# Every second state's product with C moves from VectorE to GpSimd in a fused gated block with a selective scan

### Which function is being tuned?

```python
x = x + tanh(g_xattn[0]) * cross_attention(layernorm(x), ctx)       # four batches of 256 x 256
x = x + tanh(g_ffn[0])   * gated_ffn(layernorm(x))                  # 704 hidden columns, per token
x = x + tanh(g_xattn[1]) * scan(ctx, z=layernorm(x))                # below
x = x + tanh(g_ffn[1])   * expert_lookup(layernorm(x))              # top-8 of 128 x 2 keys, 2048 experts

def step(state, xs):                     # the scan, per channel e (256) and state n (16)
    d_t, B_t, C_t, u_t = xs
    dA = exp(d_t[..., None] * A)
    state = state * dA + (d_t * u_t)[..., None] * B_t[:, None, :]
    y_t = einsum('ben,bn->be', state, C_t)
    return state, y_t
y = (y + D[None, :, None] * u) * silu(z)
```

### What was edited?

States with an even number (counted over both halves, 16 of 32) are "kept": their scan reads the decay in PSUM and writes its result to SBUF (`hk`, four slots of two blocks, in a part of the arena that is not otherwise used in this stage). GpSimd multiplies a kept state with C in place, both blocks in one 128x1024 instruction, ahead of the dBu of four states later. VectorE multiplies the odd states as before. The bank of a kept unit goes back to ScalarE when its scan has ended. TensorE adds a kept state as a pair of units, behind the first unit of the following state. The work of the other stages is unchanged; waits for all of y wait for both counters.

```diff
+KEPT = 4
+        hk = arena[:, 0:4 * T].rearrange("p (s c t) -> p s c t", s=KEPT, c=NC)
+        def kept(g):
+            return g % 2 == 0
+        def nth(g):
+            return g // 2
+        def product_done(engine, g):
+            if kept(g):
+                engine.wait_ge(hk_ready, nth(g) + 1)
+            else:
+                engine.wait_ge(hc_ready, nth(g) * NC + NC)
 # GpSimd
+            def times_c(g):
+                slot, mine = g % STATES, hk[:, nth(g) % KEPT]
+                pool.wait_ge(c_loaded[slot], 16 * (g // STATES + 1))
+                pool.wait_ge(scanned, g * NC + NC)
+                pool.tensor_tensor(mine, mine, cbc[:, slot, :].unsqueeze(1).to_broadcast([P, NC, HT]), ALU.mult)\
+                    .then_inc(hk_ready, 1)
...
+                    if kept(b * NPB + n):
+                        times_c(b * NPB + n)
                     if b * NPB + n + STATES < 2 * DS:
                         times_b(b * NPB + n + STATES)
 # ScalarE, decay
-                    act.wait_ge(hc_ready, g - BANKS + 1)
+                    was = g - BANKS
+                    if kept(was // NC):
+                        act.wait_ge(scanned, was + 1)
+                    else:
+                        act.wait_ge(hc_ready, nth(was // NC) * NC + was % NC + 1)
 # VectorE, scan
-                dve.tensor_tensor_scan(h_ps[:, g % BANKS, :], h_ps[:, g % BANKS, :], dBu[:, g // NC % STATES, g % NC, :], 0.0,
+                if kept(g // NC):
+                    n = nth(g // NC)
+                    if n >= KEPT:
+                        dve.wait_ge(y_kept, n - KEPT + 1)
+                    h = hk[:, n % KEPT, g % NC, :]
+                else:
+                    h = h_ps[:, g % BANKS, :]
+                dve.tensor_tensor_scan(h, h_ps[:, g % BANKS, :], dBu[:, g // NC % STATES, g % NC, :], 0.0,
                                        ALU.mult, ALU.add).then_inc(scanned, 1)
...
-                    times_c(b, k)
+                    if not kept(k // NC):
+                        times_c(b, k)
 # TensorE
+            def add_kept(b, pair):
+                n = b * NPB // 2 + pair
+                pe.wait_ge(hk_ready, n + 1)
+                add_unit(hk[:, n % KEPT, 0, :], 0, None)
+                add_unit(hk[:, n % KEPT, 1, :], 1, y_kept)
...
-                add_y(b, 0)
                 gate_up(b, 2)
-                add_y(b, 1)
+                add_y(b, 2)
                 gate_up(b, 3)
-                add_y(b, 2)
+                add_kept(b, 0)
...
-                for k in range(12, UNITS):
-                    add_y(b, k)
+                add_y(b, 14)
+                add_kept(b, 3)
+                add_y(b, 15)
```

More of the change, by code:

```diff
@@ L179, in build @@
             "da_ready", "dbu_ready", "scanned", "hc_ready", "y_added"))
+        hk_ready, y_kept = sem("hk_ready"), sem("y_kept")
         xl_ready, xlT_ps, xlT_ready = sem("xl_ready"), sem("xlT_ps"), sem("xlT_ready")
@@ L221, in turn_ps, with all_added @@
             return T_ps if i == 0 else mm_ps
+        def kept(g):
[7 more added lines that the diff above has]
+                engine.wait_ge(hc_ready, nth(g) * NC + NC)
+        def all_added(engine, iterations):
+            engine.wait_ge(y_added, iterations * UNITS // 2)
+            engine.wait_ge(y_kept, iterations * NPB // 2)
         @block.sync
@@ L262, in spread_c @@
                 if g >= STATES:
-                    sp.wait_ge(hc_ready, (g - STATES + 1) * NC)
+                    product_done(sp, g - STATES)
                 sp.dma_start(cbc[:, slot, :], scratch[DS + state:DS + state + 1, half * HT:half * HT + HT].broadcast_to([P, HT]))\
@@ L364, in _ @@
             power(TB, NT - TB, 2 * B + 3)
-            pool.wait_ge(y_added, B * UNITS)
+            all_added(pool, B)
             pool.wait_ge(keys_step, 2 * HB + 1 + 2 * TB)
@@ L503, in save_y @@
             def save_y():
-                act.wait_ge(y_added, HB * UNITS)
+                all_added(act, HB)
                 for i in range(HB):
@@ L558, in _ @@
             act.activation(zT[:, B - 1], mm_ps, ACT.Silu).then_inc(sz_ready, 1)
-            act.wait_ge(y_added, B * UNITS)
+            all_added(act, B)
             def keys_in(i):
@@ L730, in times_c @@
                 dve.wait_ge(scanned, g + 1)
-                if g >= SLOTS:
-                    dve.wait_ge(y_added, g - SLOTS + 1)
-                dve.tensor_tensor(hc[:, g % SLOTS, :], h_ps[:, g % BANKS, :], cbc[:, state % STATES, :], ALU.mult)\
+                n = nth(state) * NC + g % NC
+                if n >= SLOTS:
+                    dve.wait_ge(y_added, n - SLOTS + 1)
+                dve.tensor_tensor(hc[:, n % SLOTS, :], h_ps[:, g % BANKS, :], cbc[:, state % STATES, :], ALU.mult)\
                    .then_inc(hc_ready, 1)
@@ L801, in _ @@
             gated(1)
-            dve.wait_ge(y_added, B * UNITS)
+            all_added(dve, B)
             for i in range(HB, B):
@@ L1044, in turn_z, with add_unit @@
                 turn(mm_ps, zl, zT_ps)
+            def add_unit(src, c, signal):
+                for t in range(HB * TB):
+                    last = pe.matmul(yT_ps[:, t // TB, t % TB, c * P:c * P + P], src[:, t * P:t * P + P],
+                                     ident[:, :], is_transpose=True, start=False, stop=False, skip_group_check=True)
+                if signal is not None:
+                    last.then_inc(signal, 1)
             def add_y(b, k):
                 g = b * UNITS + k
[L1048 to L1053, removed]
+                n = nth(g // NC) * NC + g % NC
+                pe.wait_ge(hc_ready, n + 1)
+                add_unit(hc[:, n % SLOTS, :], g % NC, y_added)
+            def add_kept(b, pair):
[3 more added lines that the diff above has]
+                add_unit(hk[:, n % KEPT, 1, :], 1, y_kept)
             def gate_up(b, i):
@@ L1095, in _ @@
                 gate_up(b, 4)
-                add_y(b, 4)
+                add_y(b, 6)
                 gate_up(b, 5)
-                add_y(b, 5)
-                add_y(b, 6)
+                add_kept(b, 1)
                 if more:
@@ L1105, in _ @@
                 down_x2(b)
-                add_y(b, 8)
-                add_y(b, 9)
+                add_y(b, 10)
+                add_kept(b, 2)
                 if b:
@@ L1112, in _ @@
                     turn_z(b - 1)
-                add_y(b, 10)
                 add_y(b, 11)
```

### What does the profiler show before the change?

How to read it: one execution, slowest core, us unless ns; L and a number is a source line. 1 busy time by engine, 2 the same in 40 slices (tenths; PEclk the granted TensorE clock), 3 DMA queues, 4 the chain that set the end, 5 groups by cost and what they waited for, 6 DMA issues and landing times.

```text
span 413.5 us, 6288 instructions
## 1 busy us (share of the span) xinstructions
PE 331.2 (80%) x2216; PEld 265.4 (64%) x2216; DVE 319.6 (77%) x804; ACT 147.8 (36%) x258; POOL 102.4 (25%) x75
## 2 busy tenths in 40 slices
PE   5672778857986699668772887988995999999897
PEld 2211557645864597456552676877885889988786
DVE  3934679997999899989968489639993997599730
ACT  1348855443744455435333234201421114212200
POOL 5050168555255535553301410000000000000000
PEclk9685579995999699969795699899998999999999
DMA  7579015232323223332100001010201020102100
GB/s 206 202 272 368 8 61 169 101 103 101 102 104 101 101 103 103 101 103 77 51 1 0 2 0 40 2 38 2 52 14 40 2 63 10 28 0 63 39 2 25
DMA packets 21097, 30.62 MB, mean 74 GB/s; under 512 B 3096, under 2 KB 11376, under 8 KB 20816
## 3 DMA queue, kind: packets, MB, share of 16 engines
q1 hardware_dynamic: 17376, 25.11, 19.6%
q10 hardware_dynamic: 3456, 5.04, 3.7%
q0 software_dynamic: 240, 0.16, 0.3%
HBM read 25.97 MB, written 1.18 MB: 66 GB/s over the span
## 4 chain that ended last, share of the span: by engine, by line
PE 29%; DVE 15%; issue 3%; DMA 2%; SPq 2%; ACT 1%; POOL 0%; DVEq 0%; ACTq 0%; POOLq 0%
PE ps L1182 10%; PE ps L1162 7%; PE ps L1174 6%; PE ps L1149 2%; PE ps L1071 2%; DVE sb_arena L912 2%; DMA sb_arena<-sb_arena 2%; SPq L282 2%; DVE ps L722 1%; PE ps L1135 1%; DVE sb_arena L814 1%; DVE sb_top L826 1%; DVE sb_topi L831 1%; DVE sb_arena L920 1%; DVE sb_eq L874 1%
## 5 line engine op out<-in xcount | busy, mean ns | idle before, releaser
L348 POOL TENSOR_TENSOR sb_arena<-sb_du,sb_arena 128x1024 f32<-128x1024 f32 x32 | 75.1, 2354 | 69.1 <-DVE ps L722 63.9
L722 DVE TENSOR_TENSOR_SCAN ps<-ps,sb_arena 128x512 f32<-128x512 f32 x64 | 78.2, 1221 | 5.2 <-ACT ps L490 2.8
L1051 PE MATMUL ps<-sb_ident,sb_arena 128*128 128x128 f32 x256 | 44.4, 307 | 30.7 <-DVE sb_arena L734 30.5
L490 ACT ACTIVATE ps<-sb_delta,sb_A 128x512 f32<-128x512 f32 x64 | 43.8, 688 | 47.6 <-DVE sb_arena L734 45.3
L1051 PEld LDWEIGHTS ps<-sb_ident,sb_arena 128*128 128x128 f32 x256 | 32.0, 154 | 42.3 <-DVE sb_arena L734 38.3
L1182 PE MATMUL ps<-sb_e_up,sb_arena 128*128 128x256 f32 x256 | 57.1, 382 | 1.4 <-DVE sb_arena L814 1.4
L1162 PE MATMUL ps<-sb_arena,sb_e_down 128*128 128x256 f32 x256 | 56.0, 379 | 0.7 <-ACT sb_du L572 0.7
L1182 PEld LDWEIGHTS ps<-sb_e_up,sb_arena 128*128 128x128 f32 x256 | 48.1, 190 | 8.4 <-DVE sb_arena L814 1.6
L1162 PEld LDWEIGHTS ps<-sb_arena,sb_e_down 128*128 128x128 f32 x256 | 48.6, 190 | 7.4 <-ACT sb_du L572 0.9
L734 DVE TENSOR_TENSOR sb_arena<-ps,sb_arena 128x512 f32<-128x512 f32 x64 | 43.9, 686 | 2.6
L814 DVE TENSOR_TENSOR sb_arena<-sb_arena,ps 128x2048 f32<-128x2048 f32 x8 | 18.3, 2287 | 29.8 <-PE ps L1174 29.8
(11 more groups left out here) (141 smaller groups left out, 451.4 us busy)
## 6 DMA issues: line engine op xcount, KB each, us to landing
sb_arena<-bc_scratch SPq DMA_DIRECT2D x64, 256.0 KB, 3.4
sb_arena<-sb_arena SPq DMA_DIRECT2D x32, 96.0 KB, 2.2
sb_e_down<-e_downT ACTq DMA_DIRECT2D x1, 2048.0 KB, 10.2
sb_e_up<-e_up ACTq DMA_DIRECT2D x1, 2048.0 KB, 17.5
sb_x<-x SPq DMA_DIRECT2D x1, 1024.0 KB, 8.4
out<-sb_delta SPq DMA_DIRECT2D x8, 128.0 KB, 1.7
sb_gate_w<-gate_wT SPq DMA_DIRECT2D x1, 704.0 KB, 7.5
sb_up_w<-up_wT SPq DMA_DIRECT2D x1, 704.0 KB, 8.6
```

What stands on the lines that cost most here:

```text
L348: pool.tensor_tensor(dBu[:, slot], du[:, :, half * HT:half * HT + HT], bbc[:, slot, :].unsqueeze(1).to_broadcast([P, NC, HT]), ALU.mult).t ...
L490: act.activation(h_ps[:, g % BANKS, :], delta[:, c, half * HT:half * HT + HT], ACT.Exp, scale=A[:, c * DS + state:c * DS + state + 1]).the ...
L722: dve.tensor_tensor_scan(h_ps[:, g % BANKS, :], h_ps[:, g % BANKS, :], dBu[:, g // NC % STATES, g % NC, :], 0.0, ALU.mult, ALU.add).then_i ...
L1051: last = pe.matmul(yT_ps[:, t // TB, t % TB, c * P:c * P + P], hc[:, g % SLOTS, t * P:t * P + P], ident[:, :], is_transpose=True, start=Fa ...
```

### How fast was the old version?

| | |
|---|---|
| time, median of 3 (lowest to highest) | 415.81 us (415.63 to 421.47) |
| the profiled execution: its own time, its span | 415.25 us, 413.5 us |
| TensorE busy | 331.2 us (80%) |
| VectorE busy | 319.6 us (77%) |
| ScalarE busy | 147.8 us (36%) |
| GpSimd busy | 102.4 us (25%) |
| mean granted TensorE clock | 0.889 |

### What was predicted before the run?

The prediction took VectorE to bound the scan stage: 22.0 us of products leave it, waits of 4.1, 2.1 and 4 us take some back, about 12 us remain, so 416 - 12 = 404 us, range 397 to 411.

### What happened to the run time?

| | before | after |
|---|---|---|
| time, median (lowest to highest) | 415.72 us (414.89 to 421.47, 4 runs) | 408.95 us (407.70 to 410.29, 4 runs) |
| the profiled execution: its time, its span | 415.25, 413.5 us | 408.88, 407.1 us |
| first scan's start to last scan's start, in the profile | 162.0 us | 155.2 us |

The account below looks back on a forecast made before the run.

Parts of the forecast that it names:

- the likeliest class, faster by over 2%: Whole kernel: faster by over 2%, chance 0.76, beside 0.18 for within 2% and 0.06 for slower by over 2%.
- VectorE bounds the scan and GpSimd can take the work: Scan stage: VectorE busy 31.92 and 33.55 of 35 us; GpSimd, busy 16 to 19, fits 37.6 us more, but closely.
- two states: Scan stage: for two states GpSimd would need 7.1 us, VectorE about 7.6 us instead of about 9 us.
- the gain is cut by about 10 us of waits for TensorE and ScalarE: Scan stage: of 22 us saved, 4.1, 2.1 and 4 us are lost to waits, leaving about 12 us.
- 4.1 us at the FFN's first gates of the later passes: Start of three later passes: products saved in two units become a longer wait, 3 x 2 x 0.686 = 4.1 us.
- 2.1 us at the last pass's decay: Last pass: VectorE waits for a decay behind TensorE's work; about three saved products are lost, 2.1 us.
- 4 us at the attention's mix (its result, added to x) and the FFN's down product: A shorter pass should bring new waits for TensorE, in an order of its own, at both places; estimated 4 us.
- such a hindrance only for the scans: 32 kept scans writing SBUF beside GpSimd slow from 1.221 to 2.354 us: 430 us; slower by over 2%, chance 0.06.
- the 22.0 us that the 32 products should free: Scan stage: 32 of 64 products leave VectorE at 0.686 us each, 22.0 us, all on the pace-setting engine.

### Why was the prediction right in its direction and too high in its gain?

The forecast was 404 us from 416, range 397 to 411; measured were 408.95 us, ratio 0.984 (0.980 to 0.989). The range held it, but the likeliest class, faster by over 2%, did not come: the gain was 6.5 us and not 12.

**That VectorE bounds the scan and GpSimd can take the work: right.** VectorE lost 32 of its 64 products with C. GpSimd's 37.6 us of new products fitted: in the profile after, TensorE's weight loads waited for one only twice, 1.8 us in all. The input dBu was never late for a scan either, but for the first scan of the stage, in both kernels. GpSimd fitted with more room than forecast: two states took 9.7 us of the stage (155.2 us for 32 states), not 7.6 us.

**That the gain is cut by about 10 us of waits for TensorE and ScalarE: right in kind, 7.2 us in size.** The forecast had 4.1 us at the FFN's first gates of the later passes, 2.1 us at the last pass's decay, and 4 us at the attention's mix (its result, added to x) and the FFN's down product. The profile shows 3.1 us more at the FFN's gates, 0.8 us more at the decay of unit 13 of a pass's 16 units, and 3.3 us at the mix.

**The step that failed: the sum had no term for VectorE's instructions being held by GpSimd.** The prediction thought of such a hindrance only for the scans, as the way to a slower kernel. The scans did not suffer: 1.212 us when writing to SBUF, 1.220 us in PSUM. What suffered were the two tensor_scalar instructions that end a layer-norm statistic. They read and write two numbers per partition in SBUF, take 0.17 us where GpSimd is idle, and were held until GpSimd's 2.35 us instruction ended, up to 2.53 us. Before, GpSimd's dBu happened to be nearly over when they came (0.44 to 0.49 us); now, in the four long cases, GpSimd's dBu behind a kept product was about to begin, had just begun, or was a third of the way through. That is 6.1 us more (4.4 us to 10.5 us), counted as VectorE's busy time.

**A term that was too large: the 22.0 us that the 32 products should free.** The prediction multiplied the mean row, 0.686 us. Instructions of VectorE overlap at their ends: from a product's start to the next instruction's start it is 0.60 us, which makes 19.3 us. The scans, counted in the same way, took 1.2 us less than before. The account then closes: 19.3 + 1.2 us freed, less 7.2 us of waits, 0.5 us in which VectorE waited for its own statistic, and 6.1 us of held statistics, is 6.7 us; the scan stage became 6.8 us shorter. That the result still lies inside the range is partly luck: waits forecast too high hid a part of what the sum left out.

The Trainium skill (page "SBUF — State Buffer", section "Who interferes with whom") says that tensor_scalar, where its operands allow it, can run in a mode that takes a port pair shared with GpSimd, locked for a whole instruction, and that tensor_reduce on this chip never does. The profiles agree: the same statistics written as tensor_reduce took 0.15 us in the middle of a GpSimd instruction. The same section of the Trainium skill also says that an instruction with at most one SBUF input, outside such modes, does not contend; the scans, with one input in PSUM, agree at 1.21 us.

**The main cause of the small gain, as the runs show it,** is the holding of the statistics, 6.1 us; with these two instructions written as reductions the ratio went from 0.984 to 0.975. Behind them stands a second obstacle, which took 2.5 us of that gain back as waits: ScalarE's order. It copies the last batch's transposed gate input z, which waits for TensorE's FFN down product, ahead of the decay of unit 13, and a VectorE that arrives earlier waits there. The two hide one another, and removing either alone brings the kernel before nothing that its time shows. Ratios to the kernel before, with 95% intervals:

| | kernel before | changed kernel |
|---|---|---|
| as it is | 1 | 0.984 (0.980 to 0.989) |
| statistics as reductions | 0.997 (0.992 to 1.003) | 0.975 (0.971 to 0.979) |
| z copy behind unit 13, in the last pass behind unit 15 | 0.999 (0.995 to 1.002) | 0.974 (0.968 to 0.979) |
| both | not run | 0.943 (0.937 to 0.949) |

Each alone gives the changed kernel 4 us; together they give 17 us, and the time is 394.55 us, 21 us under the 415.82 us of the kernel before on that chip. Both edits together were not run in the kernel before. There its own profile gives them at most about 5 us (an estimate: the 2.8 us that it waited for the decay of unit 13, and 2.0 us by which its statistics, 4.4 us, were longer than the reductions' 2.4 us). With the copy moved its scan did become 2.6 us shorter in the profile, but the part behind it took 2.6 us longer, at a lower granted clock.

With the reductions alone VectorE waited 1.5, 1.5 and 3.2 us for the decay of unit 13 in the three later passes; with both edits that wait is gone and the longest left is 1.8 us. With the copy moved alone the statistics still took up to 2.56 us, and only the last pass, by 3.1 us, became clearly shorter. Together the two give 9 us more than the sum of each, and most of it stands in VectorE's waits for the gates, the decay and the mix. Moving the copy cut them from 17.3 to 9.4 us where the statistics were reductions. Where the statistics were held it cut them from 14.6 to 13.4 us only: VectorE came so late that it waited just 0.2 us each for the decay in the second and third pass, and 2.4 us came back as waits at the gates and the mix. Where the last 2 us come from isn't shown.

**What the runs speak against:** TensorE's order at the end of a pass as the cause. When TensorE added the last kept pair ahead of unit 14 instead of behind it, the wait where the second pass begins fell from 2.30 to 0.74 us, and the time stayed (410.03 us, ratio 0.988, 0.979 to 0.998); the same pass waited longer at the mix and a decay, and the granted clock fell to 0.57 in between, so other orders aren't ruled out. Whether GpSimd's added work costs anything beyond the held statistics isn't decided: with its product cut to a sixteenth the statistics took 0.78 us at most and the scan was 2.8 us shorter, but the kernel's 407.44 us (ratio 0.984, 0.971 to 0.996) has too wide an interval.

### What carries over to other kernels?

Price what leaves an engine by the distance from its start to the next instruction's start, not by its row: 0.60 us here, not 0.686 us. When work moves from VectorE to GpSimd, look in the trace for short VectorE instructions whose end falls on the end of a GpSimd instruction: such waits are counted as busy, and their length depends on where they fall in GpSimd's instruction; beside the busier GpSimd of this kernel the longest went from 0.49 to 2.53 us. When the bounding engine gets faster, each in-order engine beside it has a next instruction that may stand behind a slow one; move what is not urgent (here a copy whose result is used only after the scan) behind what feeds the bound. Test such edits together: alone, each of the two gave 1%, both gave 4%.

### What did the runs show of the hardware?

A VectorE instruction of two elements per partition was held through a second GpSimd instruction that began after it: at 81.41 us it came while a first one ran (to 81.60 us), the next began at 81.56 us, and VectorE's ended at 83.94 us. GpSimd itself showed no loss: 2.352 and 2.356 us a piece, as before.

VectorE's rows overlap: a scan starts 0.60 us after a product whose row lasts 0.68 us (108.65 and 109.25 us, kernel before).

The granted TensorE clock fell after a stretch with little work. In the changed kernel TensorE was busy for 0.63 of 4.90 us ahead of a pass's end and then had its transposes to do at a granted 0.50, the 1.2 GHz level (stretches of the changed kernel; us, PE, PEld, DVE, ACT, POOL busy, granted clock, DMA share, GB/s):

```profile
130.00:134.90 4.90, 0.63 (x4) 0.42 (x4) 4.36 (x11) 2.51 (x5) 4.37 (x2) 0.84 0.27 94
134.90:138.60 3.70, 3.65 (x17) 3.65 (x18) 3.61 (x4) 2.40 (x4) 3.49 (x4) 0.50 0.39 131
```
